# Fill transfers spread among the block loads of units 4 to 11, and twelve late scatters instead of six ahead of the first store

## What was changed

The eight fills of `pool` are no longer issued together ahead of the load of unit 6 but one by one, each ahead of the load of one of the units 4 to 11. Twelve late scatters instead of six go out before the first store, and so four instead of ten among the stores, in units 3 to 6; the wait for the first eight and the rewriting of the ids now also stand ahead of the first store.

```diff
-            def pad():
-                for e in range(E):
-                    row = sp.value_load(ct_i[0:1, e:e + 1], min_val=0, max_val=E * CAP)
-                    sp.dma_start(pool[bass.ds(row, UNIT), :].rearrange("(p a) w -> p (a w)", p=P), fill[:, :]
-                                 ).then_inc(padded, 16)
+            def pad(e):
+                row = sp.value_load(ct_i[0:1, e:e + 1], min_val=0, max_val=E * CAP)
+                sp.dma_start(pool[bass.ds(row, UNIT), :].rearrange("(p a) w -> p (a w)", p=P), fill[:, :]
+                             ).then_inc(padded, 16)
 
             def load(u, k, done):
                 row = sp.value_load(unit_row[0:1, bass.ds(u, 1)], min_val=0, max_val=E * CAP)
                 if isinstance(u, int) and u == 0:
                     head_sent()
-                if isinstance(u, int) and u == UNROLL:
-                    pad()
+                if isinstance(u, int) and 4 <= u < 4 + E:
+                    pad(u - 4)
                 if done(k, UNROLL) is not None:
 
                     sp.wait_ge(blk_T[k], done(k, UNROLL))
@@
             late = [(g, which, b) for g in range(HEAD, NS) for which in range(2) for b in range(B)]
-            at_once = 6 + B * 2 * (NS - HEAD - 1)
+            at_once = 12 + B * 2 * (NS - HEAD - 1)
```

## The computation

```python
x = x + gnn(_layernorm(x), adj, ...)          # first 25 nodes of each batch
# xt: _layernorm(x), N = 8192 tokens, E = 8, TOP_K = 2, H = 512
logits = xt @ Wr + br
top_p, top_idx = jax.lax.top_k(jax.nn.softmax(logits), 2)
weights = top_p / top_p.sum(-1, keepdims=True)
xe = normed(xt)[None] * ln_g[:, None] + ln_b[:, None]
h = gelu(einsum('end,edh->enh', xe, W1) + b1)
y = einsum('enh,ehd->end', h, W2) + b2
out = x + (weights[:, :, None] * y_of_the_chosen_two).sum(1)
```

## Where the time went without the edit

| | us |
|---|---|
| median of 3 runs | 469.52 (464.69 to 470.22) |
| the profiled execution's own time | 460.92 |
| its span | 459.2 |
| busy: PE, DVE, ACT, POOL | 314.7, 345.9, 298.0, 293.6 |
| mean granted TensorE clock | 0.861 |
| one scatter (L518) on POOL, mean | 1.03, and 0.30 idle ahead of the next |
| one store transfer (L568) on POOL, mean | 1.11, two for each unit |
| PE's transposes (L1308), one unit to the next, 220.77 to 223.62 | 2.85 |
| a block load from issue to landing, median | 2.1 |
| PE busy of 226 to 232 / 268 to 300 / 300 to 340 | 6.00 / 32.00 / 40.00 |

### One profiled run, no edit

One profiled execution on the slowest core, in us unless ns is written; L12 is line 12 of the kernel. 1 busy time (PEld: TensorE's weight loads), 2 busy tenths in 40 slices (PEclk: granted clock), 3 DMA queues, 4 the chain that ended last, 5 costly groups with the idle time before them and its releaser, 6 DMA issues.

```text
span 459.2 us, 10973 instructions
## 1 busy us (share of the span) xinstructions
PE 314.7 (69%) x2726; PEld 273.6 (60%) x2727; DVE 345.9 (75%) x889; ACT 298.0 (65%) x607; POOL 293.6 (64%) x302
## 2 busy tenths in 40 slices
PE   1466076996778051487997999999999999960000
PEld 0344065894665040376996899999999999950000
DVE  6666866523278598284998799999999999970995
ACT  2476277236800571293998699999999999940863
POOL 2025777777777787525777777777777777774000
PEclk9999999999575555597999899999999999995555
DMA  6897111111111111534423333333333333212999
GB/s 179 224 336 215 52 49 52 48 52 52 56 43 52 60 42 46 146 105 99 102 77 82 88 97 92 92 92 92 92 93 92 87 81 78 70 49 68 353 370 310
DMA packets 73554, 51.24 MB, mean 112 GB/s; under 512 B 26829, under 2 KB 68125, under 8 KB 73526
## 3 DMA queue, kind: packets, MB, share of 16 engines
q1 hardware_dynamic: 64886, 34.06, 28.0%
q0 software_dynamic: 8640, 16.87, 11.3%
HBM read 28.56 MB, written 23.14 MB: 113 GB/s over the span
## 4 chain that ended last, share of the span: by engine, by line
PE 51%; DVE 19%; DMA 7%; issue 6%; SPq 6%; POOL 5%; ACT 4%; POOLq 0%; DVEq 0%; ACTq 0%
PE bank L1326 16%; PE bank L1344 10%; PE bank L1349 5%; POOL picked L568 4%; PE bank L1221 4%; PE bank L1249 3%; DMA shared<-picked 3%; PE bank L1308 3%; PE bank L1230 3%; DVE stats L860 2%; PE bank L1188 2%; PE bank L1199 2%; PE bank L1208 1%; PE bank L1207 1%; DMA shared<-pool 1%
## 5 line engine op out<-in xcount | busy, mean ns | idle before, releaser
L568 POOL DMA_INDIRECT picked<-shared,kept x142 | 157.5, 1109 | 56.9 <-issue 42.1
L518 POOL DMA_INDIRECT pool<-rows,pos x128 | 131.8, 1030 | 64.2 <-issue 37.2
L686 ACT ACTIVATE shared<-bank,b1T,scl 128x256 f32<-128x256 f32 x284 | 136.9, 562 | 26.1 <-PE bank L1326 20.0
L1326 PE MATMUL bank<-shared,w1p 128*128 128x256 f16 x852 | 108.7, 279 | 0.1
L1344 PE MATMUL bank<-w2p,shared 128*128 x568 | 106.6, 275 | 2.3 <-DVE shared L1094 2.3
L1094 DVE SCALAR_TENSOR_TENSOR shared<-shared,scl 128x1024 f16<-128x1024 f32 x71 | 90.8, 1278 | 0.5 <-ACT shared L694 0.5
L1349 PE MATMUL bank<-w2p,shared 128*128 x568 | 90.8, 220 | 0.0
L1326 PEld LDWEIGHTS bank<-shared,w1p 128*128 x852 | 82.0, 100 | 10.7 <-issue 0.7
L1221 PE MATMUL bank<-ident,xt 128*128 128x128 f32 x64 | 22.8, 460 | 57.7 <-ACT xt L610 57.7
L1344 PEld LDWEIGHTS bank<-w2p,shared 128*128 128x128 f16 x568 | 56.1, 99 | 8.9 <-issue 2.9
L1349 PEld LDWEIGHTS bank<-w2p,shared 128*128 128x128 f16 x568 | 56.0, 99 | 1.7
(11 more groups left out here) (195 smaller groups left out, 389.3 us busy)
## 6 DMA issues: line engine op xcount, KB each, us to landing
shared<-pool SPq DMA_DIRECT2D x71, 129.0 KB, 2.1
shared<-picked SPq DMA_DIRECT2D x16, 512.0 KB, 6.4
res<-in_x_dram SPq DMA_DIRECT2D x8, 512.0 KB, 6.2
out_dram<-res SPq DMA_DIRECT2D x16, 256.0 KB, 6.0
picked<-shared,kept POOLq DMA_INDIRECT x142
w1f<-in_L_ffn_W_dram SPq DMA_DIRECT2D x1, 2048.0 KB, 11.1
w2f<-in_L_ffn_W_dram SPq DMA_DIRECT2D x4, 512.0 KB, 10.2
pool<-rows,pos POOLq DMA_INDIRECT x128, 2.3
```

The lines of the kernel that those rows point to most:

```text
L518: po.indirect_dma_start(pool, bass.IndirectOffsetOnAxis(ap=pos[:, g, b, which:which + 1], axis=0), rows[:, g, b, :], None).then_inc(landed ...
L568: po.indirect_dma_start(picked, bass.IndirectOffsetOnAxis(ap=kept[:, n, a:a + 1], axis=0), ob[:, n, a, :], None, bounds_check=2 * N - 1, o ...
L686: ins = act.activation(hf[:, k % 2, c * UNIT:(c + 1) * UNIT], bank[2 * (k % 2) + c // 2][:, (c % 2) * UNIT:(c % 2 + 1) * UNIT], ACT.Gelu, ...
L1326: mm = pe.matmul(o, w1p[:, bass.ds(w + (2 * c + wa) * P, P)], bT[:, k % 2, xa * UNIT:(xa + 1) * UNIT], start=(m == 0), stop=(m == 2))
```

## On the chip

Run time went down by 3.0%.

The kernel after takes 449.54 us (median of 4; 446.93 to 450.93) beside 467.11 us before (median of 4; 461.99 to 470.22): 0.970 of before, 95% interval 0.961 to 0.979, so 2 to 4 per cent faster. An execution more than 1.5 per cent above the fastest of its kernel counts as slow and is left out of the ratios, here two of the four of before (469.52 and 470.22 us). A second comparison of the same two kernels gives 451.72 beside 462.95 us, 0.974 (0.969 to 0.979). The profiled execution took 446.93 us, its span is 445.2 us against 459.2 before.

A forecast was written before the change was run, and what follows sets the result against it. The prediction took TensorE's starvation in the first dozen units of the expert loop as what counts: 12.4 us lost before, less 2 for the spread fills and 1 for the second hole, gains 9.4 us, giving 460.2 us, from 454 to 467.

The forecast's parts named there:

- both holes: Two stretches in the first dozen units of the expert loop where TensorE starves; together 12.4 us before the change.
- The hole at the eight fills: SyncE issues eight fills ahead of unit 6's load: TensorE idle 4.30 us, next unit 2.7 us more; closed by the change.
- The second hole: GpSimd behind, SyncE waits for the store at 245.07: TensorE 3.5 us late, 1.9 more at low clock; closes or 1 us.
- The spreading of the fills: Up to unit 11, fills between loads slow SyncE, so TensorE loses about 2 us in small pieces.
- The forecast's own 3.6 us a unit: SyncE's predicted need per unit up to unit 11, with the fills one by one, against TensorE's 2.85 us.
- the loop is TensorE's, so the gain reaches the end: Behind the early units TensorE paces the expert loop, so the whole 9.4 us gain was to reach the end.
- The forecast other side: Starvations of units 7 to 11 lower the clock, first store waits for first scatters; the holes only move, for 470 us.

## Review

### Why the prediction was right in direction and too small

The prediction was 460.2 us, 9.4 us less than before, between 454 and 467; the kernel takes 449.5 us. It was right in direction, and both holes closed as it said. It was outside its range because it started from too high a time of before, and because its sum put at nothing what a backlog of GpSimd costs behind the last unit; a third piece, ahead of the loop, lay outside any sum of the change.

**The main cause.** TensorE starves less, and that is mostly the work of sending twelve of the late scatters (those of the last group of tokens) ahead of the first store instead of six. Before the change GpSimd had three transfers a unit, a scatter and two stores, 4.3 us against TensorE's 2.85, for ten units (timeline of GpSimd, before):

```profile
237.84 1.20 POOL L518 DMA_INDIRECT pool<-rows,pos  x1 [0.31 <-issue]
239.34 0.99 POOL L568 DMA_INDIRECT picked<-shared,kept  x1 [0.30 <-issue]
240.63 1.28 POOL L568 DMA_INDIRECT picked<-shared,kept  x1 [0.30 <-issue]
```

Its stores fell up to 10.6 us behind, SyncE waited for them ahead of its block loads, and TensorE waited for the blocks. Between 205 and 260 us SyncE waited this long for landed stores before (in total, times, longest):

```profile
SPq L454 <- DMA picked<-shared,kept: 11.1, 5, 3.5
```

In the same stretch it waited 9.5 us with the fills spread alone, 1.0 us with the twelve scatters alone, and not at all after the whole change (0.5 us in its second trace). With the scatters alone the kernel takes 0.980 of before, and 8.3 us less from the first evacuation to the last stored row. With the fills spread alone it takes 0.993, and the same stretch is as long as before (219.3 and 219.1 us). With both it is 208.1 us in one trace and 211.7 in another, so what the fills add to the scatters is not resolved by these runs.

**The two holes (forecast: 12.4 us lost before, 3 after).** In the profiled pair TensorE lost 12.4 us between units 5 and 20 before and 4.1 after: 8.3 us won, not 9.4. The hole at the eight fills closed as forecast: TensorE starts unit 7 at 204.79 us, 2.85 behind unit 6. But the two holes are not separate terms of a sum: with the fills spread alone this hole closed too, and its gain was gone by the last stored row. The second hole closed to 0.2 us (forecast about 1). The spreading of the fills was sized too small: 2 us were forecast for units 7 to 11, and 3.9 were measured. SyncE needed 3.6 to 4.2 us from one load to the next and TensorE started on each block as soon as it was there, so each unit cost SyncE's time. The forecast's own 3.6 us a unit would have made 3.0 us over these four units and not 2.

**The step that was missing: a backlog is paid at the end too.** The prediction asked only whether GpSimd's backlog holds TensorE and then said that "the loop is TensorE's, so the gain reaches the end". It does, and more: in the long part of the loop GpSimd does not catch up. Its stores start 5.2 us behind the evacuation (VectorE's copy of a unit's result, which they store) for 50 units before, and 2.4 after, constant to some hundredths. The loop ends only when they are stored: from the last evacuation to the last stored row 9.47 us before, 6.88 after. That the lag would stay could be read from the page before (two store transfers of 1.11 us, each with 0.30 us ahead of it, make 2.82 us, just TensorE's unit of 2.85), and the tail was not in the sum. With the fills at every second load the same 2.6 us came back into the tail (9.46 us, lag 5.2), and with the scatters alone the tail was as short as after (6.89). In seven traces of these kernels with lags of the last unit from 3.5 to 7.4 us, the tail is that lag and 3.4 us each time. The 2.6 us are those of the profiled pair: the kernel after, profiled once more, had a lag of 3.6 us and a tail of 8.17, 1.3 less than before.

**What no sum of the change could hold: 3.0 us ahead of the loop.** In the profiled pair the first unit is evacuated 3.0 us earlier, since 64 products of the folded bias took 10.55 us instead of 13.65 and the table that the first loads need was ready 3.2 us earlier (181.5 us, not 184.7). Both kernels do the same work there, 100 us ahead of the change, and both start it at 84.25. The rows of windows before,

```profile
85.00:88.00 3.00, 3.00 (x16) 3.00 (x16) 1.71 (x4) 2.42 (x7) 2.39 (x3) 1.00 0.08 26
88.00:91.00 3.00, 3.00 (x16) 3.00 (x15) 0.00 (x0) 0.88 (x3) 2.39 (x3) 1.00 0.24 72
```

and after,

```profile
85.00:88.00 3.00, 3.00 (x29) 3.00 (x28) 2.00 (x4) 2.15 (x7) 2.39 (x3) 1.00 0.16 48
88.00:91.00 3.00, 3.00 (x17) 3.00 (x17) 0.00 (x0) 1.14 (x3) 2.08 (x4) 0.55 0.15 45
```

show 16 products in 3 us before and 29, then 17, after (first count in brackets; the third number from the end is the granted clock). Before, TensorE keeps the slower pace through all the products; after, it has the faster one for some 3 us and then the slower. The clock column gives 1.00 for before, so it doesn't explain the pace there. That TensorE was at 1.2 GHz is inferred from the pace of 16 in 3 us, close to the 17 that after has where the record says 0.55. The Trainium skill, page "TensorE: Matmul & The Clock Gate", section "Part 1: The HAM clock gate", has the observation that sets the clock run freely, not started anew by a kernel, and the point of a change vary from run to run. By that the pace would be scattered over the executions; here it went with the number of scatters in all eight traces, and nothing was tried that shows why, so its cause stays open. It is worth less than 3 us as a rule: in the four other traces with twelve or more scatters ahead the first unit is evacuated at 200.6 to 201.9 us, against 202.0 before. There the table was ready early (180.2 to 181.2 us) but the first block load had to wait for the scatters of the first seven groups. The last of these started at 180.8 to 184.0 us, against 179.9 in the first trace of after.

**The level.** The prediction took its 460.2 us off a median of three executions, 464.69, 469.52 and 470.22 us; a fourth took 461.99. In the two later comparisons the kernel before took 464.4 and 463.0 us (median of 13 each). So of the 10.7 us between 460.2 and 449.5 some 5 to 6.5 us, about half, are the base and no step of the reasoning: 9.4 us off 463.0 would have been 453.6, where the second comparison has 451.7 for the kernel after.

**The forecast other side** (small starvations of units 7 to 11 lower the clock, the first store comes late) did not happen: idle times of 0.2 to 1.0 us a unit left the granted clock at 1.00 from 196 us to the end of the loop, and the last of the twelve scatters went out at 198.63, so that the first store started at 199.89, 0.96 us behind its evacuation, much as before (0.9). In the second trace of the kernel after it started 2.3 us behind.

### What to carry to other kernels

When an engine off the main path falls behind and needs as long for a unit as the engine that paces the loop, its backlog is not worked off. It is clipped by whatever buffer runs out first, which stops the main engine, and the rest is paid behind the last unit; so follow the lag over all units and add the tail to the sum. One-off work is best put into that engine's idle time ahead of the loop, as twelve scatters were here (the kernel took 0.980 of before with them alone), and not one by one into units that have no slack. Two delays that feed on each other don't add: try each part of a change alone before crediting it. And take the time that a gain is counted from with care: here it was off by as much as half the gain.

### What the runs showed of the hardware

GpSimd's lag (from the end of a unit's evacuation by VectorE to the start of its store) does not drift: it stays at one of 0.9, 2.4, 3.6, 5.2 and 6.5 us, some 1.3 to 1.6 us apart, one store transfer with the 0.30 us ahead of it, for tens of units. The two store transfers of a unit take 0.98 and 1.25 us in the loop, and 0.98 and 0.98 us behind it, where VectorE has little to do; with 0.30 us ahead of each that is 2.84 against 2.56 us. The longer one stands each time at the same place of VectorE's round. Before, for one, it starts within this VectorE operation (timelines of VectorE and GpSimd):

```profile
327.76 1.28 DVE L1094 SCALAR_TENSOR_TENSOR shared<-shared,scl 128x1024 f16<-128x1024 f32 x1
328.66 1.25 POOL L568 DMA_INDIRECT picked<-shared,kept  x1 [0.30 <-issue]
```

The Trainium skill, page "SBUF — State Buffer", section "SBUF: two separate sides", has it that VectorE and GpSimd share a pair of ports as an exclusive lock, also for a VectorE operation with two SBUF inputs against a GpSimd operation that reads SBUF, and the loser waits. The trace agrees: the VectorE operation above has two SBUF inputs and ends at 329.04 us, 0.38 us into the transfer, which ends 0.87 us later. It is so throughout the trace of before: 65 store transfers start within such an operation, 0.24 to 0.78 us ahead of its end, and each ends 0.86 to 0.87 us behind that end, so it is the longer the earlier it starts (1.09 us to 1.64). The 15 that meet no such operation take 0.98 to 0.99 us. In the kernel after with all sixteen late scatters ahead, one that started 1.16 us ahead of the end took 2.01 us. That the ports are the reason was not tried by changing the operation.

The constant lag follows from these numbers. A transfer that meets the operation ends 0.86 us behind it; with 0.30 us, the other transfer of 0.98 and another 0.30 the next one starts 2.44 us behind it, which is 0.41 us ahead of the end of the next such operation, 2.85 us after the last. So it meets it again, as the overlaps of about 0.4 us in the traces show, and GpSimd cannot gain on VectorE while VectorE keeps this round. It gained where TensorE had no block and VectorE's operation did not come (the lag fell to 0.87 us in the hole at the fills).
